# Cross-attention and feed-forward block on 8 cores: TensorE's order of value products, pair sums and maxima

### What is the reference?

```python
q, k, v = heads(layernorm(x) @ W_q.T + b_q), heads(ctx @ W_k.T + b_k), heads(ctx @ W_v.T + b_v)   # 16 heads of 32
scores = where(mask == 0, -inf, q @ k.T / sqrt(32))        # x: (4, 1024, 512), ctx: (4, 2048, 512)
x = x + softmax(scores) @ v @ W_o.T + b_o
x = x + tanh(layernorm(x) @ weight @ aux_weight1 @ aux_weight2 + bias)
```

### Which lines change?

In attention the order goes two units at a time. Ahead it was, for each unit, two halves of scores, the unit before's values product, and at every second unit a pair's sums, with maxima between any two of these. Now it is, for units u and u+1: scores u (two halves), then in one run the values products of u-2 and u-1 and a pair's sums, then scores u+1 (two halves). Maxima stand only at the five places between, by `SHARES`; 22 instead of 14 stand ahead of the attention, with the second transposition among them, and the rate is 3.0 instead of 3.2. The last pair's sums come after the last values product. The take of the sums by VectorE moves by one unit, the third division by one unit.

```diff
--- before.py
+++ after.py
@@ -177,9 +177,10 @@
         oj_ps, x1_done, yT_ps, yT_h, yT_l, f_ps, f_b, f_tanh, y_done, y_last, y_stored, chain = sems(
             "oj_ps x1_done yT_ps yT_h yT_l f_ps f_b f_tanh y_done y_last y_stored chain")
 
-        AHEAD = 14
-        RATE = 3.2
+        AHEAD = 22
+        RATE = 3.0
         LATER = 1
+        SHARES = (0.17, 0.5, 0.67, 0.84, 1.0)
 
         BANK_PASSES = 3 * KC
         V_PASSES = GT * BANK_PASSES
@@ -194,7 +195,7 @@
 
             maxima = [("nat", hg, p) for hg in range(1, HG) for p in range(PIECES)]
             put = AHEAD
-            between = [("nat", 0, p) for p in range(PIECES)] + maxima[:LATER] + [("maxT", 0, 0)] + maxima[LATER:AHEAD]
+            between = [("nat", 0, p) for p in range(PIECES)] + maxima[:LATER] + [("maxT", 0, 0)] + maxima[LATER:PIECES + LATER] + [("maxT", 1, 0)] + maxima[PIECES + LATER:AHEAD]
             todo = []
             for n in range(ALL_PASSES):
                 todo.append(("pass", n, 0))
@@ -202,15 +203,14 @@
                     todo.append(between.pop(0))
             todo += between
             waiting = 0
-            for u in range(UNITS):
-                steps = [("scores", u, 0), ("scores", u, 1)]
-                if u:
-                    steps.append(("weigh", u - 1, 0))
-                if u >= 3 and u % 2:
-                    steps.append(("den", (u - 3) // 2, 0))
-                for i, step in enumerate(steps):
-                    todo.append(step)
-                    to = min(AHEAD + int(RATE * (u + (i + 1) / len(steps))), len(maxima))
+            for u in range(0, UNITS, 2):
+                tiled = [("weigh", u - 2, 0), ("weigh", u - 1, 0)] if u else []
+                if u >= 4:
+                    tiled.append(("den", (u - 4) // 2, 0))
+                steps = [[("scores", u, 0)], [("scores", u, 1)], tiled, [("scores", u + 1, 0)], [("scores", u + 1, 1)]]
+                for share, step in zip(SHARES, steps):
+                    todo += step
+                    to = min(AHEAD + int(RATE * (u + 2 * share)), len(maxima))
                     before = put // PIECES
                     todo += maxima[put:to]
                     put = to
@@ -220,15 +220,15 @@
                         waiting -= 1
                         if waiting == 0:
                             todo.append(("maxT", put // PIECES, 0))
-            todo.append(("weigh", UNITS - 1, 0))
+            todo += [("weigh", UNITS - 2, 0), ("weigh", UNITS - 1, 0), ("den", PAIRS - 1, 0)]
             return todo + [("den_unit", UNITS - 2, 0), ("den_unit", UNITS - 1, 0)]
 
 
-        TAKE, DIVIDE, HIGH_A, LOW_A = (5, 9, 13), (10, 11, 13), (12, 13, 15), (13, 14)
+        TAKE, DIVIDE, HIGH_A, LOW_A = (6, 10, 14), (10, 11, 14), (12, 13, 15), (13, 14)
+        PAIRS = UNITS // 2 - 1
+        DENS = PAIRS + 2
         ORDER = unit_order()
         assert [n for what, n, _ in ORDER if what == "den"] == list(range(UNITS // 2 - 1))
-        PAIRS = UNITS // 2 - 1
-        DENS = PAIRS + 2
 
         def more_order():
```

### What does the profiler show before the change?

One profiled execution on the slowest core, in us unless ns is written; L12 is line 12 of the kernel. 1 busy time (PEld: TensorE's weight loads), 2 busy tenths in 40 slices (PEclk: granted clock), 3 DMA queues, 4 the chain that ended last, 5 costly groups with the idle time before them and its releaser, 6 DMA issues.

```text
span 165.7 us, 2059 instructions; the slowest of 8 cores (163.4 to 165.7 us)
## 1 busy us (share of the span) xinstructions
PE 148.6 (90%) x736; PEld 98.2 (59%) x736; DVE 109.7 (66%) x214; ACT 79.1 (48%) x121; POOL 79.7 (48%) x52
## 2 busy tenths in 40 slices
PE   0669886993999999999999999999999989999991
PEld 0537665682888888878864434345433326888890
DVE  0517996143254567777797856758699896699862
ACT  3121478862655322122258968448478962211341
POOL 1002679998660000004993997969849640000081
PEclk9995999999999999999999999999999999999999
DMA  4979998999909996535025000000000002000015
GB/s 129 141 168 365 316 338 210 198 297 163 211 27 232 227 262 210 211 67 191 0 32 229 0 0 0 4 4 0 0 4 2 2 4 67 8 2 0 0 63 190
DMA packets 8976, 18.95 MB, mean 114 GB/s; under 512 B 1394, under 2 KB 2306, under 8 KB 8322
## 3 DMA queue, kind: packets, MB, share of 16 engines
q1 hardware_dynamic: 8642, 17.73, 40.4%
q0 software_dynamic: 320, 1.05, 2.1%
HBM read 11.24 MB, written 1.05 MB: 74 GB/s over the span
## 4 chain that ended last, share of the span: by engine, by line
PE 63%; DMA 15%; POOL 5%; SPq 5%; issue 5%; DVE 3%; ACT 2%; POOLq 0%
PE ps L559 13%; PE ps L410 10%; DMA ctx_sb<-in_ctx,rows_i 10%; PE ps L393 7%; PE ps L395 7%; PE ps L394 7%; PE ps L439 7%; PE ps L429 5%; DMA w_raw<-in_w 5%; PE ps L447 4%; DVE m_run L973 3%; POOL sums L858 3%; SPq L318 3%; POOL ctx_sb L834 2%; SPq L317 2%
## 5 line engine op out<-in xcount | busy, mean ns | idle before, releaser
L973 DVE TENSOR_REDUCE m_run<-ps 128x1 f32<-128x512 f32 x64 | 44.0, 692 | 16.9 <-PE ps L410 16.3
L698 ACT ACTIVATE prob<-ps 128x1024 f32<-128x1024 f32 x32 | 31.3, 1023 | 12.4 <-PE ps L429 12.0
L858 POOL TENSOR_TENSOR sums<-prob 128x2048 f32<-128x2048 f32 x7 | 32.1, 4589 | 10.4 <-ACT prob L698 10.4
L410 PE MATMUL ps<-ks,qs 97*128 97x512 f32 x64 | 26.7, 420 | 0.4 <-DVE m_run L973 0.4
L429 PE MATMUL ps<-qs,ks 99*128 99x512 f32 x64 | 20.3, 411 | 0.0
L410 PEld LDWEIGHTS ps<-ks,qs 97*128 97x128 f32 x64 | 11.9, 187 | 13.7 <-DVE m_run L973 10.1
L841 POOL TENSOR_TENSOR wf_lo<-wf_raw,wf_hi 128x512 fp32r<-128x512 f32 x4 | 5.1, 1291 | 28.4 <-ACT wf_hi L670 28.4
L439 PE MATMUL ps<-prob,vals 128*32 128x512 f32 x128 | 17.0, 604 | 0.0
L899 POOL TENSOR_TENSOR y_out<-y_out,x 128x512 f32<-128x512 f32 x3 | 3.9, 1295 | 23.9 <-ACT y_out L817 23.9
L429 PEld LDWEIGHTS ps<-qs,ks 99*128 99x128 f32 x64 | 11.3, 189 | 6.6 <-ACT prob L698 3.2
L471 PE MATMUL ps<-w_hi 128*128 128x512 f32 x16 | 6.1, 520 | 7.5 <-ACT w_hi L670 7.5
(11 more groups left out here) (135 smaller groups left out, 325.6 us busy)
## 6 DMA issues: line engine op xcount, KB each, us to landing
w_raw<-in_w SPq DMA_DIRECT2D x8, 256.0 KB, 8.0
x_sb<-in_x SPq DMA_DIRECT2D x1, 1024.0 KB, 11.2
wq_raw<-in_wq SPq DMA_DIRECT2D x1, 1024.0 KB, 10.3
wk_raw<-in_wk SPq DMA_DIRECT2D x1, 1024.0 KB
wv_raw<-in_wv SPq DMA_DIRECT2D x1, 1024.0 KB
w_raw<-in_w SPq DMA_DIRECT2D x1, 1024.0 KB, 27.5
qs<-qst_hi SPq DMA_DIRECT2D x4, 256.0 KB, 8.0
ks<-kst_hi SPq DMA_DIRECT2D x4, 256.0 KB, 3.8
```

The source lines that it names most:

```text
L410: M.matmul(ps[:, 4 + turn % 2, :], qs[0:MASK_ROW + 1, h, qt * P:(qt + 1) * P], ks[0:MASK_ROW + 1, h, :], start=True, stop=True).then_inc(n ...
L698: A.activation(prob[:, u % 4, 2 * half:2 * half + 2, :], ps[:, 2 * half:2 * half + 2, :], ACT.Exp, scale=SCALE).then_inc(exp_done, 1)
L858: G.tensor_tensor(sums[:, pair % 2, :, :], prob[:, u % 4, :, :], prob[:, u % 4 + 1, :, :], ALU.add).then_inc(sum_done, 1)
L973: V.tensor_reduce(dst, ps[:, 4 + turn % 2, :], AX, ALU.max).then_inc(nat_done, 1)
```

### What were the times without the change?

| | |
|---|---|
| time, median of 3 | 167.29 us (166.87 to 169.04) |
| profiled execution: time, span | 167.57 us, 165.7 us |
| cores, spans | 163.4 to 165.7 us |
| PE busy, PEld busy | 148.6 us (90%), 98.2 us (59%) |
| DVE, ACT, POOL busy | 109.7 us (66%), 79.1 us (48%), 79.7 us (48%) |
| chain that ended last | PE 63%, DMA 15%, POOL 5% |
| first scores start, first product of the output projection starts | 84.98 us, 138.01 us |
| last exponential of attention ends | 134.31 us |

### What happened to the run time?

Run time went up by 2.2%.

The changed kernel takes 170.76 us (median of 5, 169.99 to 173.68) against 166.87 us (median of 5) for the one before; the ratio of the times is 1.0224, with a 95% interval of 1.017 to 1.0278. Executions in which cores of one half of the chip ran at a lower clock are left out of the ratio, so it is not quite that of the two medians. The changed kernel is slower, by 1.7 to 2.8%; whether by more than 2% the interval leaves open. The profiled execution took 170.75 us with a span of 168.9 us, 3.2 us more than before in both.

A forecast was written before the change was run, and what follows sets the result against it. TensorE's order was taken to bound attention (53.0 us): pairs of 7.5, 20.0, 18.3 and 6.4 give 52.2 us, starting 2.1 later, so it ends 1.3 later. 167.3 + 1.3 = 168.6, taken as 168.4 us, range 164.6 to 171.0.

The forecast's parts named there:

- The start of attention, 2.1 us later: Ahead of attention: eight maxima at 0.23 us each, with one transposition, moved ahead make attention start 2.1 us later.
- a risk: In the passes: VectorE, 93% busy with maxima, holds TensorE back, making the kernel 1 to 2 us slower than forecast.
- Three microseconds saved by fewer switches: TensorE in attention: eighteen runs of narrow products become eight, 3.0 us less.
- The price of one switch: TensorE in attention: one switch between narrow and wide products costs about 0.3 us.
- The chain through ScalarE: Attention: long run, scores' latency, two exponentials and fourth half make 6.1 us for two units without maxima, against 5.4 before.
- the pairs with maxima: Attention: with maxima as filler 6.75 us a pair, about as before (6.8); three such pairs 20.0 us.
- the first pair: Start of attention: the first two units were put at 7.5 us.
- The last pairs: Late attention: three pairs without maxima 18.3 us, then the last with its tail 6.4 us.
- the tail: End of attention: the last pair with its closing products was put at 6.4 us.
- maxima as filler: Attention: maxima fill TensorE's time beside the tie to ScalarE, keeping a pair at 6.75 us, about as before (6.8).
- a wait of 0.9 us for the maxima's rows: Attention in the kernel before: TensorE's 0.9 us wait for the maxima's rows goes, already counted in the attention sum.
- The wait of 0.5 us for a pair's sum: Attention in the kernel before: TensorE's 0.5 us wait for the pair's sum goes, already counted in the attention sum.

### Why was the prediction right, and which of its terms was too small?

**The main cause.** The kernel became slower because the values products of two units and a pair's sums now form one run of 2.71 us, while the four banks of scores let ScalarE have only two halves (1.94 us) in hand. Each engine waits for the other in turn: TensorE waits 3.0 us for exponentials ahead of scores, where it waited for none before, and two units without maxima took 6.14 us instead of 5.45 and 5.28 in the order unit by unit with the same maxima ahead. That order, with 22 maxima ahead, rate 3.0 and nothing else changed, took 82.18 us from the first pass of the values' projection to the output projection; the kernel before took 82.79. The order in pairs, with its places for the maxima and the later divisions, added 3.5 us (85.70): 2.6 in the three pairs of units without maxima, 1.1 up to the first run, and little elsewhere. With exponentials over half of their columns (0.54 us instead of 0.97) attention fell by 4.7 us in the changed order (53.93 to 49.20) and by 1.1 in the order of before (53.02 to 51.92), and the changed order was the shorter one by 0.7 us up to the output projection (80.98 against 81.69). So it is ScalarE's time in the chain that costs, and not the products or their switches.

**The start of attention, 2.1 us later.** Right: 2.0 us on every core. That is eight maxima and a transposition at 0.23 us each, with no loss in the passes of the projections. That VectorE, at 0.69 us a maximum, would hold TensorE back there had been named as a risk; it kept up. It fell behind at the start of attention instead.

**Three microseconds saved by fewer switches.** The price of one switch agrees with the trace (eight narrow products take 0.88 us in front of other narrow ones and 0.97 in front of a wide one, and the wide ones at either side take 0.1 us more). The whole saving of ten switches is shown by no run. With exponentials over half of their columns attention is 2.7 us shorter in the changed order (49.20 against 51.92), of which 2.1 are the maxima and the transposition moved ahead. That leaves 0.6, and with full exponentials the maxima's move alone had already given 0.6 beyond the work that it moved. Part of the saving may be hidden in the waits for exponentials (0.8 us in all) that remain even so.

**The chain through ScalarE.** Two units without maxima were put at 6.1 us, as a chain of the long run, the scores' latency, two exponentials and the fourth half. From run to run they took 6.15, 6.14 and 6.13. This term was right. With the exponential 0.43 us shorter the pair took 5.31, 0.83 less, which is two exponentials' saving: it is a chain and no coincidence.

The Trainium skill, "TensorE: Matmul & The Clock Gate", in the section "Step-by-step: what each phase is for", says that the weights of the next product load while this one runs and that the fill and drain of neighbours overlap. The trace agrees where nothing waits (products start 0.23 us apart), and shows what is lost where something does: behind a narrow run, or behind a wait for ScalarE, the next start comes 0.34 us after instead of 0.23.

**The step that failed: the pairs with maxima, and the first pair above all.** Attention was put at 52.2 us, 0.8 less than before; it took 53.93, 0.9 more. The last pairs fit (18.3 expected, 18.4 measured; the tail 6.4 and 6.3). The first, counted up to the end of the first run, took 8.5 us instead of 7.5, and the three with maxima 20.7 instead of 20.0. Up to the first run it is VectorE in the main that sets the pace. Its timeline in the changed kernel:

```profile
81.88 2.09 DVE L973 TENSOR_REDUCE m_run<-ps 128x1 f32<-128x512 f32 x3 [0.24 <-PE ps L410]
...
84.79 7.48 DVE L973 TENSOR_REDUCE m_run<-ps 128x1 f32<-128x512 f32 x11 [0.32 <-PE ps L410]
92.73 0.69 DVE L973 TENSOR_REDUCE m_run<-ps 128x1 f32<-128x512 f32 x1 [0.46 <-PE ps L410]
```

and TensorE and ScalarE beside it:

```profile
88.45 0.98 PE L410 MATMUL ps<-ks,qs 97*128 97x512 f32 x2
89.63 0.50 PE L410 MATMUL ps<-ks,qs 97*128 97x512 f32 x1 [0.20 <-DVE m_run L973]
89.97 0.64 PE L429 MATMUL ps<-qs,ks 99*128 99x512 f32 x2
...
90.64 1.94 ACT L698 ACTIVATE prob<-ps 128x1024 f32<-128x1024 f32 x2 [0.75 <-PE ps L429]
```

Eleven maxima follow one another without a gap (84.79 to 92.27). Three stand in a row between the first and the second unit's scores, and take TensorE 1.5 us (88.45 to 89.97) where three at 0.23 would be 0.7. So the scores of unit 1 start 2.7 us after those of unit 0 (87.27 to 89.97), and ScalarE idles 0.75 us ahead of their exponentials. The forecast priced maxima inside attention as 0.23 us of TensorE and named VectorE's 0.69 only for the passes. With those short exponentials this piece still took 8.05 us: about 0.4 of the 1.0 us belongs to the exponentials, and the rest is put down to VectorE by the timeline alone, as no run took its time away. The three pairs with maxima fell from 20.7 to 19.7 us with the short exponentials. So there, too, the tie to ScalarE costs time, and maxima as filler did not hide as much of it as was reckoned.

**A wait that was none.** The forecast also counted a wait of 0.9 us for the maxima's rows in the kernel before as time that would go. It was idle time of the weight loads; the product behind it started less than 0.1 us late. The wait of 0.5 us for a pair's sum did go, but a wait of 0.6 us for the last exponential came in its place.

**The whole time.** 168.4 us was forecast and 170.76 measured. That is slower, as said, and inside the range of 164.6 to 171.0, but only 0.2 us below its upper end. Up to the output projection 1.3 us more were forecast and 2.9 came, over twice as much; a change within 2% had been given 0.74, and the measured interval (1.7 to 2.8%) lies mostly above that. The mechanism was right, and the number fell inside thanks to the width of the range. Of the 3.2 us between the two profiled executions, 2.9 lie where the change acts and 0.3 ahead of it. Of the 3.9 us between the medians the remaining 0.7 cannot be placed: it is no more than cores differ in the start of the first pass (52.1 to 55.5 us in the changed kernel).

### What carries over to other kernels?

Before putting several blocks of one engine's work into one longer run, compare its length with what the other engine has in hand: here 2.7 us of narrow products against two buffers of 0.97 us. The 0.3 us that a saved switch is worth are lost when the run makes two overlapping engines take turns, and then the pair costs the run plus the latency plus all exponentials that must end before the next run. A maximum that goes through another engine is to be priced with that engine's time wherever several stand in a row.

### What did the runs show of the hardware that had not been expected?

In the order in pairs without the earlier maxima, TensorE idled 1.8 us for a DMA. On six of eight cores attention then took 58.4 to 58.6 us instead of the 56.9 of the other two. On each of the six the granted clock fell from 2.4 to 1.2 GHz at the end of that wait or just behind it, and its mean over attention was 0.97; on the other two it stayed 1.00. On the slowest core sixteen column products took 2.83 us instead of 1.92 at the lower clock; a core of the 56.9 us had the same wait of 1.8 us and kept the full clock. So one wait can cost almost its own length once more, or not; what decides between the cores stays open.
